# VectorE's turn of each head's q, and the first head's low half, each one step earlier

### What does this kernel compute?

```python
q = xn @ Wq                                  # 16 heads of 128
k, v = split(xn @ Wkv)                       # one head, shared
q, k = l2norm(q * 16.0) * 4.0, l2norm(k) * 4.0
attn = softmax(einsum('bhid,bjd->bhij', q, k))
out = einsum('bhij,bjd->bhid', attn, v)      # 1024 keys, 512 own queries a core
y = layernorm(out.reshape(B, N, 2048) @ Wout) * g_out
```

### Which lines change?

The first head's turn stands behind the low half of step 1 (it was behind that of step 2), the second head's behind that of step 2 (it was step 3). The first head's low half is made in step 4, behind that step's `p_split` and ahead of its sum; it was in step 5, ahead of `p_split` and behind the sum of step 4. The second head's low half stays in step 7. Nothing else moves, and no operation is added.

```diff
-    AT_SCALE, AT_TURN, AT_MOVED, AT_QT = (1, 2), (2, 3), (4, 6), (5, 7)
+    AT_SCALE, AT_TURN, AT_MOVED, AT_QT = (1, 2), (1, 2), (4, 6), (4, 7)
...
-                    if s in AT_QT:
-                        qt_moved_split(k + 1, AT_QT.index(s))
+                    if s == AT_QT[1]:
+                        qt_moved_split(k + 1, 1)
                     if s == AT_DEN_EVEN:
                         den_inverse(2 * k)
                     if s == AT_Y_EVEN:
                         y_add(2 * k)
                     p_split(n)
                     if s in AT_TURN:
                         q_turn(k + 1, AT_TURN.index(s))
+                    if s == AT_QT[0]:
+                        qt_moved_split(k + 1, 0)
                     if s == 0:
                         sum_unit(2 * k, 2)
```

### Where does the old version spend its time?

How to read it: one execution, slowest core, us unless ns; L and a number is a source line. 1 busy time by engine, 2 the same in 40 slices (tenths; PEclk the granted TensorE clock), 3 DMA queues, 4 the chain that set the end, 5 groups by cost and what they waited for, 6 DMA issues and landing times.

```text
span 328.6 us, 4566 instructions; the slowest of 8 cores (325.9 to 328.6 us)
## 1 busy us (share of the span) xinstructions
PE 291.9 (89%) x1649; PEld 252.6 (77%) x1649; DVE 269.5 (82%) x431; ACT 204.5 (62%) x298; POOL 33.0 (10%) x57
## 2 busy tenths in 40 slices
PE   7978995999599959997799959995999999999992
PEld 5977874887488848885688748874888999889891
DVE  4787987879777978697878777797769999898895
ACT  2567965497559863987488554965574865244460
POOL 3351200020002000200001000200020000121122
PEclk9999996999989997999799968999899999999997
DMA  6840220101101020102010201011000000000000
GB/s 171 199 80 1 64 58 8 64 0 25 41 15 51 1 64 2 64 1 64 2 64 0 59 8 32 1 24 42 1 1 2 0 2 2 1 0 2 2 31 33
DMA packets 16935, 10.53 MB, mean 32 GB/s; under 512 B 4624, under 2 KB 16400, under 8 KB 16912
## 3 DMA queue, kind: packets, MB, share of 16 engines
q1 hardware_dynamic: 16640, 10.24, 12.1%
q10 hardware_dynamic: 272, 0.00, 0.0%
HBM read 6.56 MB, written 0.52 MB: 22 GB/s over the span
## 4 chain that ended last, share of the span: by engine, by line
PE 33%; DVE 31%; issue 13%; ACT 11%; DMA 5%; SPq 3%; POOL 2%; POOLq 0%; ACTq 0%; DVEq 0%
PE ps_s L1058 8%; DVE sum_a L667 7%; DVE p_lo L656 6%; PE ps_out L1082 6%; PE ps_aux L1032 5%; PE ps_aux L1101 5%; ACT p_hi L474 4%; DMA qT<-q_turns 4%; DVE acc_y L699 4%; SPq L315 3%; ACT p L473 3%; PE ps_s L1175 3%; DVE den L686 2%; DVE sum_b L840 1%; PE ps_aux L1186 1%
## 5 line engine op out<-in xcount | busy, mean ns | idle before, releaser
L656 DVE TENSOR_TENSOR p_lo<-p,p_hi 128x1024 fp32r<-128x1024 f32 x60 | 73.0, 1218 | 30.1 <-ACT p_hi L474 30.0
L473 ACT ACTIVATE p<-ps_s 128x1024 f32<-128x1024 f32 x60 | 61.7, 1028 | 51.9 <-PE ps_s L1058 51.3
L1058 PE MATMUL ps_s<-qT_lo,kT_hi 128*128 128x512 f32 (+1 forms) x152 | 57.4, 378 | 22.4 <-DVE qT_lo L638 22.4
L474 ACT ACTIVATE p_hi<-ps_s 128x1024 fp32r<-128x1024 f32 x60 | 61.6, 1027 | 0.0
L1058 PE MATMUL ps_s<-qT_hi,kT_hi 128*128 128x512 f32 (+1 forms) x152 | 56.8, 373 | 0.0
L1058 PE MATMUL ps_s<-qT_hi,kT_lo 128*128 128x512 f32 (+1 forms) x152 | 56.6, 373 | 0.0
L1058 PEld LDWEIGHTS ps_s<-qT_lo,kT_hi 128*128 128x128 f32 x152 | 29.5, 194 | 29.8 <-DVE qT_lo L638 25.0
L1082 PE MATMUL ps_out<-p_hi,v_lo 128*128 128x512 f32 (+1 forms) x136 | 51.8, 381 | 0.0
L1082 PE MATMUL ps_out<-p_lo,v_hi 128*128 128x512 f32 (+1 forms) x136 | 50.1, 369 | 0.0
L1082 PE MATMUL ps_out<-p_hi,v_hi 128*128 128x512 f32 (+1 forms) x136 | 50.1, 368 | 0.0
L1058 PEld LDWEIGHTS ps_s<-qT_hi,kT_hi 128*128 128x128 f32 x152 | 29.9, 197 | 4.9
(11 more groups left out here) (168 smaller groups left out, 590.5 us busy)
## 6 DMA issues: line engine op xcount, KB each, us to landing
qT<-q_turns SPq DMA_DIRECT2D x48, 64.0 KB, 2.1
wq_raw<-in_L_attn_Wq_dram SPq DMA_DIRECT2D x8, 256.0 KB, 3.0
wo_raw<-in_L_attn_Wout_dram SPq DMA_DIRECT2D x8, 256.0 KB, 2.8
x_own<-in_L_attn_x_dram SPq DMA_DIRECT2D x2, 256.0 KB, 3.6
x_other<-in_L_attn_x_dram SPq DMA_DIRECT2D x2, 256.0 KB, 3.7
out_dram<-y SPq DMA_DIRECT2D x4, 128.0 KB, 1.7
wkv_raw<-in_L_attn_Wkv_dram SPq DMA_DIRECT2D x1, 256.0 KB, 5.5
wi_gate<-in_L_ffn_w_gate_dram SPq DMA_DIRECT2D x1, 256.0 KB, 5.9
```

The source lines that it names most:

```text
L473: act.activation(p32[n % NB][:, :], ps_s[n % 2][:, :], ACT.Exp, scale=SCALE)
L474: act.activation(p_hi[n % NB][:, :], ps_s[n % 2][:, :], ACT.Exp, scale=SCALE).then_inc(p_done, 1)
L656: nc.vector.tensor_tensor(p_lo[n % NB][:, :], p32[n % NB][:, :], p_hi[n % NB][:, :], ALU.subtract).then_inc(p_lo_done, 1)
L1058: ins = pe.matmul(ps_s[n % 2][:, j * (W // per):(j + 1) * (W // per)], kT[a][:, (j0 + j) * P:(j0 + j + 1) * P], qT[k % 2][w][:, hd, q], st ...
```

### How fast was the old version?

| | us |
|---|---|
| time, median of 3 runs | 333.73 (333.49 to 335.27) |
| the profiled execution's own time | 330.4 |
| its span, slowest core | 328.6 (all cores 325.9 to 328.6) |
| TensorE busy | 291.9 (89%) |
| VectorE busy | 269.5 (82%) |
| ScalarE busy | 204.5 (62%) |
| VectorE waits for ScalarE's exponentials (L656 for L474) | 30.0, 19 times |
| ScalarE's high half of q waits for the move (L455) | 16.6, 6 times |
| TensorE's denominators (L1090) wait for VectorE's adds to y (L699) | 2.4, 5 times |

### What was predicted before the run?

TensorE was taken to bound the kernel's stretch, waiting for VectorE's low half; about 3.5 us of wait plus 1 of clock, cut to 3.9 us net a round, gave 23 us over six rounds: 310.5 us, range 305 to 320.

### Faster or slower?

The edit saved 10.1% of the run time.

The kernel takes 298.87 us (median of 9 runs, 298.38 to 299.87), against 333.61 us before (median of 10 runs, 331.05 to 338.95): ratio 0.8986, 95% interval 0.8961 to 0.901. The ratios go by fast runs alone: in some executions of a kernel the cores of one die run longer at a lower granted clock, and these count in the medians and ranges but not in a ratio. Forecast were 310.5 us and a range of 305 to 320. The direction was right, the gain was half as large again as forecast (34.7 against 23 us).

A forecast was written before the change was run, and what follows sets the result against it.

The forecast's parts named there:

- What bounds the stretch: TensorE, standing still once in each of six pair rounds for the next pair's first q low half, 25.0 us in all.
- The turn's part: First head's turn on VectorE comes 4.5 us sooner, but only ScalarE's 2.4 us wait for the move can go.
- The low half's part: First q head's low half on VectorE, now ahead of the sum, saves another 1.1 us.
- Wait together: Earlier turn and low half together remove about 3.5 us of TensorE's 4.1 us wait in a round.
- The adds to y: One turn (0.6 us) now stands ahead of them; the cost is mostly absorbed in TensorE's long wait afterwards.
- The clock: TensorE's clock should not fall after a short wait; 0.95 over 33 us holds about 1.6 us, counted as 1.
- VectorE as the next limit: VectorE, busy 26.8 of 33 us, will soon be the limit, so 4 to 4.5 us a round becomes 3.9 net.

### Why the prediction had the wait right and the gain too small

The main cause: before the change TensorE stood still once in each of six rounds until the low half of the next pair's first q head was made (25.0 us in all; 1.9 after), and behind each such wait its granted clock fell from 2.4 to 1.2 GHz for a few microseconds. The change brought that low half forward by enough to take away both. The six rounds went from 206.6 to 175.8 us, 30.9 us less. About 12 us of that are the clock, measured by filling the wait with unused matmuls; the other 19 us are the wait, as what is left.

- **What bounds the stretch** was said to be TensorE, waiting for the low half. Right. It was the only wait of TensorE over 0.5 us in the round, and nearly all of it went.
- **The turn's part** was said to be the 2.4 us that ScalarE waits for the moved blocks, and no more of the 4.5 us by which the turn comes sooner, as ScalarE is then busy with other work. Right. With the turns alone moved, that wait is gone (but for 1.4 us in the first round) and TensorE's falls from 4.1 to 1.3 us, of which 0.6 us turn up again as a longer wait of the denominators. The kernel takes 307.1 us against 330.7 before.
- **The low half's part** was said to be the 1.1 us of the sum it now passes. Right. A round takes 30.8 us with the turns alone and 29.65 us with both. Moved alone, it brings the kernel from 330.7 to 320.1 us, more than six times 1.1 us; the rest stands in the three rounds whose clock falls less or not at all behind the shorter wait (a round of 32.0 us beside one of 33.4).
- **Wait together.** 3.5 us a round were forecast, and about 3.2 measured (19 us over six rounds). In an ordinary round the wait for the low half fell by 3.9 us (4.09 to 0.17). The adds to y, later by one turn, were said to be mostly absorbed in TensorE's long wait. That was wrong, and small: with the long wait gone nothing absorbs them, and the denominators now wait 5.4 us in all, 2.4 before, 0.6 us more a round. They are most of the 0.6 us a round in which TensorE is idle now.
- **The clock: the first term that was mis-sized.** The prediction counted 1 us a round. With the wait filled by 13 unused matmuls a round and nothing else changed, the clock stayed up and the time fell by 11.7 us, 2.0 us a round. Beside that, TensorE's busy time in an ordinary round fell from 30.85 to 29.01 us with the change, for the same matmuls. The profile had the number nearly right, as one less the clock, times the length: a round of 34.5 us at 0.95 gives 1.7 us, one of 36.15 us at 0.91 gives 3.3, the first of 32.3 us at 0.89 gives 3.6, and all six together 13.7 us, where filling the wait made the six rounds 11.8 us shorter. Only one ordinary round was read, cut short to 33 us, and even its 1.6 us was rounded down to 1. The forecast had six such terms, so the error is about 6 us. The Trainium skill describes this pattern in "TensorE: Matmul & The Clock Gate", section "HAM oscillation — how this bites in real kernels": a wait for data throttles the engine again, and each next stretch of matmuls starts cold. This case's trace agrees, with granted clocks of 1.00, 0.65, 0.50 and 0.96 in the stretches from the wait on; but with the wait cut to about 3 us, one round of six ran on at 1.00.
- **VectorE as the next limit: the step that failed.** The prediction cut 4 to 4.5 us a round down to 3.9, since VectorE was busy for 26.8 of 33 us and would "soon be the limit". VectorE had 6.2 us of the round free, more than the 4.9 us by which an ordinary round became shorter. With 0.9 us of VectorE's work a round left out of the changed kernel, the round stayed at 29.67 us and the time at 299.2 us. TensorE, 29.0 of 29.65 us busy, is the limit. Measured from 4.5 us a round, this cost the forecast some 3.6 us.
- **What is left.** The terms add up to 7.5 us: 6 for the clock and 3.6 for VectorE, less about 2 for the wait. The prediction missed by 11.6 us. The other 4 us are not in the profiled executions, whose spans differ by 30.7 us where the medians differ by 34.7: the one before took 330.4 us, less than the median of its runs (333.6 us in this comparison; 330.7 on the later chip, from where the gain would be 31.8 us), while the changed kernel's runs all lie within 298.4 to 299.9 us. Why the kernel before varies more was not tried. A small slip stands beside them: 333.7 less 23 is 310.7 and not 310.5 us.

### What carries over to other kernels?

A long wait of TensorE costs its own length and then the slow matmuls behind it. Estimate the second part from the granted clock, round by round, as (1 - clock) times the length of the stretch; here that gave 13.7 us where 11.8 were measured, more than half as much as the 19 us of the wait itself.

Before cutting a gain because another engine "will be the limit", subtract: length of the round less that engine's busy time. Here 6.2 us were free, and a gain of 4.9 us a round came in full. Even so the engine can hold another up at one place in the round: VectorE's adds to y still cost TensorE 0.6 us a round, though VectorE has 1.6 us free.

Moving a producer forward paid only up to the next engine's free slot. Here 4.5 us sooner on VectorE were worth 2.4 us, until ScalarE reached its place in its own program order.

### What did the runs show of the hardware that was not expected?

- Waits of nearly equal length can leave the clock up or let it fall. With the low half alone moved, TensorE waited 2.9 us in one round and ran on at 1.00, and waited 3.0 us in another, where the mean was 0.95. The two rounds took 32.0 and 33.4 us. Nor does the longer wait decide: with the turns alone moved, a wait of 2.5 us in the first round was followed by a fall (0.94 on the mean). What decides between them is open.
- Matmuls whose results nobody uses made the kernel faster by 11.7 us (330.7 to 318.9 us), by keeping TensorE busy while the low half came as late as before.
